# Attention scores and maxima as fp32 row tiles of TensorE, maxima two batches ahead, products by halves of the heads

**Profile.** One profiled execution on the slowest core, in us unless ns is written; L12 is line 12 of the kernel. 1 busy time (PEld: TensorE's weight loads), 2 busy tenths in 40 slices (PEclk: granted clock), 3 DMA queues, 4 the chain that ended last, 5 costly groups with the idle time before them and its releaser, 6 DMA issues.

```text
span 347.5 us, 9685 instructions
## 1 busy us (share of the span) xinstructions
PE 263.7 (76%) x3273; PEld 195.8 (56%) x3273; DVE 224.1 (64%) x564; ACT 134.5 (39%) x286; POOL 109.0 (31%) x120
## 2 busy tenths in 40 slices
PE   0930285079999999898989897721299999999993
PEld 0520263027676757575666566511198888888882
DVE  0849878164576868778686878778346466466442
ACT  1007325305464736554564635220033333333330
POOL 5816735400233232141223333020312423323212
PEclk9985559568999999999999999965579999999998
DMA  5795000250140513223241201110221221211100
GB/s 158 233 354 246 0 2 19 57 151 12 23 160 24 164 43 89 108 78 132 55 158 28 62 23 37 50 40 19 60 62 49 71 62 47 84 53 47 55 8 3
DMA packets 13913, 27.18 MB, mean 78 GB/s; under 512 B 6115, under 2 KB 8643, under 8 KB 12597
## 3 DMA queue, kind: packets, MB, share of 16 engines
q1 hardware_dynamic: 11700, 20.60, 18.6%
q0 software_dynamic: 2176, 6.07, 5.8%
HBM read 21.26 MB, written 5.89 MB: 78 GB/s over the span
## 4 chain that ended last, share of the span: by engine, by line
PE 51%; DVE 20%; DMA 13%; issue 7%; SPq 4%; POOL 3%; ACT 1%; DVEq 0%; POOLq 0%; ACTq 0%
DMA stk<-scr 7%; PE bank L1284 7%; PE bank L1401 5%; PE bank L1415 5%; PE bank L1403 4%; PE bank L1402 4%; PE bank L1417 3%; PE bank L1416 3%; PE bank L1215 3%; DMA h_txt<-tok_tab,ids_sb 3%; PE bank L1248 2%; DVE shared L868 2%; PE bank L1216 2%; PE bank L1223 2%; POOL h_txt L443 2%
## 5 line engine op out<-in xcount | busy, mean ns | idle before, releaser
L722 ACT ACTIVATE junk<-bank,col 128x128 f32<-128x128 f32 x112 | 32.0, 368 | 78.5 <-PE bank L1403 78.5
L525 POOL TENSOR_TENSOR wl<-shared,wh 128x1024 f16<-128x1024 f32 (+1 forms) x16 | 34.0, 2128 | 68.7 <-ACT wh L664 68.7
L1401 PE MATMUL bank<-probs,wh 128*128 128x128 f16 x224 | 47.4, 226 | 1.3 <-DVE probs L1093 1.2
L1403 PE MATMUL bank<-probs,wl 128*128 128x128 f16 x224 | 47.2, 225 | 0.0
L1402 PE MATMUL bank<-probs,wh 128*128 128x128 f16 x224 | 47.2, 225 | 0.0
L640 ACT ACTIVATE probs<-bank,lnp 128x495 f32<-128x495 f32 (+1 forms) x48 | 29.8, 622 | 38.1 <-PE bank L1255 37.7
L876 DVE TENSOR_REDUCE mx_a<-bank 128x4 f32<-128x512 f32 x32 | 22.0, 688 | 19.5 <-PE bank L1216 19.5
L559 POOL DMA_INDIRECT shared<-tokrows,from_rows x14 | 14.9, 1065 | 61.8 <-DVE shared L1100 36.7
L1254 PE MATMUL bank<-nm,sel 128*37 128x37 bf16 (+1 forms) x256 | 31.7, 208 | 0.0
L1255 PE MATMUL bank<-stk,shared 128*37 128x37 f16 (+1 forms) x256 | 31.5, 208 | 0.0
L1415 PE MATMUL bank<-wh,probs 128*128 x112 | 30.7, 274 | 0.8 <-DVE probs L1109 0.3
(11 more groups left out here) (178 smaller groups left out, 666.4 us busy)
## 6 DMA issues: line engine op xcount, KB each, us to landing
shared<-w_exp SPq DMA_DIRECT2D x8, 1024.0 KB, 6.5
stk<-scr SPq DMA_DIRECT2D x32, 82.5 KB
tokrows<-rows SPq DMA_DIRECT2D x8, 256.0 KB, 2.0
scr<-parts SPq DMA_DIRECT2D x32, 41.2 KB
rb<-rows_b SPq DMA_DIRECT2D x1, 1026.0 KB, 12.9
shared<-w_small SPq DMA_DIRECT2D x1, 1024.0 KB, 9.6
shared<-patches SPq DMA_DIRECT2D x3, 296.0 KB, 4.3
shared<-w_patch SPq DMA_DIRECT2D x3, 256.0 KB, 5.0
```

The lines of the kernel that those rows point to most:

```text
L525: pool.tensor_tensor(wl[k][:, bass.ds(n * HN, HN)], wst[par][:, k * HN:(k + 1) * HN], wh[k][:, bass.ds(n * HN, HN)], ALU.subtract).then_in ...
L722: act.activation(gf[:, n, :], hidden[par][n // 4][:, (n % 4) * P:(n % 4 + 1) * P], ACT.Gelu, bias=col[:, bass.ds(e * KF + (6 + n), 1)], sc ...
L1401: mm(o, wh[k][:, bass.ds(at, P)], xs[par][:, 0, k, :], start=k == 0, stop=False)
L1403: last = mm(o, wl[k][:, bass.ds(at, P)], xs[par][:, 0, k, :], start=False, stop=k == K2 - 1)
```

**Timings so far.**

| | before |
|---|---|
| time, median of 3 runs | 347.39 us (346.01 to 347.96) |
| the profiled execution's own time | 349.38 us |
| its span | 347.5 us |
| TensorE matmul busy (PE) | 263.7 us (76%) |
| TensorE weight loads busy (PEld) | 195.8 us (56%) |
| VectorE busy (DVE) | 224.1 us (64%) |
| ScalarE busy (ACT) | 134.5 us (39%) |
| GpSimd busy (POOL) | 109.0 us (31%) |
| granted TensorE clock, share of full speed, mean | 0.893 |
| instructions | 9685 |

**Computes.**

```python
def attn(x):                        # x: (8, 165, 256), after layernorm
    Q, K, V = proj(Wq, bq), proj(Wk, bk), proj(Wv, bv)      # (8, 16, 165, 16)
    Q, K = rope(Q), rope(K)         # real = cos * even - sin * odd, the odd places are zero
    scores = einsum("bhqd,bhkd->bhqk", Q, K) / sqrt(16)
    scores = where(causal, scores, -1e10)
    att = softmax(scores)
    y = einsum("bhqk,bhkd->bhqd", att, V)
    return y.reshape(8, 165, 256) @ Wo.T + bo

def ffn(x):                         # one of 4 experts for each token
    e = argmax(softmax(x @ Wg + bg))
    return (gelu(x @ W1[e] + b1[e]) @ W2[e] + b2[e])
```

**Patch.** Queries and keys stay in fp32 as VectorE's rotation leaves them (`rot`, three buffers); their split, the scratch and the stacked tiles are gone. ScalarE makes four copies of the keys, each with one head of every four left non-zero (`keys_by_head`), and a 32-row tile of TensorE holds four heads: the four row tiles write to four banks, `bS`. Maxima use 32-row by 64-column tiles in three query groups (64, 128 and 165 keys) and are found for batch t + 2 during batch t; `maxima_rows` turns them so that four rows of 32 hold the maximum's high and low bf16 parts. The scores come in two stages, `scores_last` (the last 37 keys of all heads, and all queries of one head in four) and `scores` (the other three heads in four). Products and normalising go by halves of eight heads in banks `bY`. The masks cover only the last 64 or the first 128 queries, the exponentials lose their constant bias, and the loops over batches are unrolled. Values are projected one batch ahead instead of two, queries and keys three instead of two. The order of the engines' queues follows `batch`.

```diff
@@ ScalarE
+            def keys_by_head(b):
+                act.wait_ge(rope.sem, rope.at(b))
+                if b >= 3:
+                    act.wait_ge(sps.sem, sps.at(b - 3))
+                for j in range(GRP):
+                    act.activation(kz[b % 3][:, j, :], rot[b % 3][:, 1, :], ACT.Identity, bias=zero[:, :],
+                                   scale=headmask[:, j:j + 1]).then_inc(kz_ok.sem, 1)
...
+            def exps_last(b):
+                act.wait_ge(sps.sem, sps.at(b, "b"))
                 act.wait_ge(yps.sem, yps.at(b - 1))
+                act.activation(pr.rearrange("p (r j) n -> p r j n", r=GRP)[:, :, GRP - 1, :], banks[:, S0:S0 + GRP, 0:T],
+                               ACT.Exp, bias=zero[:, :], scale=SC).then_inc(ex.sem, 1)
+                act.activation(pr2[0:Q2, :, :].rearrange("p (r j) n -> p r (j n)", r=GRP),
+                               banks[0:Q2, S0:S0 + GRP, T:T + GRP * Q2],
+                               ACT.Exp, bias=zero[0:Q2, :], scale=SC).then_inc(ex.sem, 1)
+
+            def exps(b):
+                act.wait_ge(sps.sem, sps.at(b, "a"))
+                for r in range(GRP):
+                    act.activation(pr[:, GRP * r:GRP * r + GRP - 1, :],
+                                   bS[r][:, 0:(GRP - 1) * T].rearrange("p (j n) -> p j n", j=GRP - 1),
+                                   ACT.Exp, bias=zero[:, :], scale=SC).then_inc(ex.sem, 1)
...
+            def batch(t):
+                if t >= 1:
                     turned(t - 1)
+                exps_last(t)
+                if t + 1 < B:
+                    maxima_high(t + 1)
+                if t + 2 < B:
+                    keys_by_head(t + 2)
+                exps(t)
+                if t + 1 < B:
+                    v_rows(t + 1)
+                for half in w_halves[2 * t + 1:2 * t + 3]:
+                    w_split(*half)
@@ VectorE
-            def rope_low(b, par, half):
...
-            def spread(b, par, half):
...
-                for h in range(GRP):
-                    v.tensor_scalar(kv[:, :, h, :], stk[par][:, 1, :, :], headmask[:, h:h + 1], None, ALU.mult)\
-                     .then_inc(kz_ok.sem, 1)
...
+            def scores_of(n, heads, at=0):
+                return banks[:, S0:S0 + GRP, at:at + heads * n].rearrange("p r (e n) -> p r e n", e=heads)
+
+            def group_maxima(b, g, name, keys, at):
+                v.tensor_reduce(mx_b[:, GRP * g:GRP * g + GRP, :], scores_of(keys, 2, at), AX.X, ALU.max)\
+                 .then_inc(mx.sem, 1)
+
+            def maxima(b):
+                dve.wait_ge(mps.sem, mps.at(b, "a"))
+                group_maxima(b, 0, "a0", QB, 0)
+                group_maxima(b, 1, "a1", P, 2 * QB)
+
+            def maxima_last(b):
+                dve.wait_ge(mps.sem, mps.at(b, "b"))
+                group_maxima(b, 2, "b", T, 0)
...
+            def normalise(b, half):
+                dve.wait_ge(yps.sem, yps.at(b, f"y{half}"))
+                v.reciprocal(rden[:, half, :], bY[half][:, T:2 * T]).then_inc(ynorm.sem, 1)
+                dve.wait_ge(ynorm.sem, ynorm.at(b, f"r{half}"))
+                v.tensor_tensor(yn[:, half, :], bY[half][:, 0:T], rden[:, half, :], ALU.mult).then_inc(ynorm.sem, 1)
...
+            def batch(t):
+                if t + 2 < B:
                     rotate(t + 2, 0)
+                    rotate(t + 2, 1)
+                if t >= 1:
                     turned(t - 1)
+                if t + 1 < B:
+                    maxima_low(t + 1)
+                if t >= 2:
+                    gate(t - 2, 0, t % 2, t - 2)
...
+                if t >= 1:
+                    text(t - 1)
...
+                normalise(t, 0)
+                if t + 2 < B:
+                    maxima(t + 2)
+                normalise(t, 1)
+                if t + 2 < B:
+                    maxima_last(t + 2)
@@ TensorE
+            def query_group(b, q0, keys, at):
+                for u in range(2):
+                    for r in range(GRP):
+                        last = mm(bS[r][QB * u:QB * u + QB, at:at + 2 * keys], rot[b % 3][group(r), 0, q0:q0 + QB],
+                                  kz[b % 3][group(r), 2 * u:2 * u + 2, 0:keys], start=False, stop=True,
+                                  skip_group_check=True)
+                return last
+
+            def later_keys(r, keys, at, start):
+                mm(bS[r][:, at:at + 2 * keys].rearrange("p (e n) -> p e n", e=2)[:, :, keys - QB:keys], identb,
+                   mask_b.unsqueeze(1).to_broadcast([P, 2, QB]), start=start, stop=False, skip_group_check=True)
+
+            def maxima(b):
                 pe.wait_ge(kz_ok.sem, kz_ok.at(b))
+                for r in range(GRP):
+                    if b >= 2:
+                        pe.wait_ge(ex.sem, ex.at(b - 2, f"a{r}"))
+                    elif b == 1:
+                        pe.wait_ge(mx.sem, mx.at(0, "b"))
+                    later_keys(r, QB, 0, True)
+                    later_keys(r, P, 2 * QB, False)
+                query_group(b, 0, QB, 0)
+                query_group(b, QB, P, 2 * QB).then_inc(mps.sem, 1)
+
+            def maxima_last(b):
+                pe.wait_ge(mx.sem, mx.at(b, "a1"))
+                for r in range(GRP):
+                    later_keys(r, T, 0, True)
+                query_group(b, QB0, T, 0).then_inc(mps.sem, 1)
...
+            def less_maximum(o, b, r, j, keys, queries):
+                return mm(o, sel[group(r), j, 0:keys.stop - keys.start], nm[b % 2][group(r), queries], start=False, stop=False,
+                          skip_group_check=True)
+
+            def dots(o, b, r, j, keys, queries):
+                return mm(o, kz[b % 3][group(r), j, keys], rot[b % 3][group(r), 0, queries], start=False, stop=True,
+                          skip_group_check=True)
...
+            def scores_last(b):
+                pe.wait_ge(nm_lo.sem, nm_lo.at(b))
+                if b + 1 < B:
+                    pe.wait_ge(mx.sem, mx.at(b + 1, "b"))
                 else:
+                    pe.wait_ge(ex.sem, ex.at(b - 1))
+                for r in range(GRP):
+                    mm(bS[r][:, 0:P], identb, mask_t, start=True, stop=False, skip_group_check=True)
+                    mm(bS[r][:, T:T + GRP * Q2], identb, mask_t2.unsqueeze(1).to_broadcast([P, GRP, Q2]), start=False,
+                       stop=False, skip_group_check=True)
+                for part in (less_maximum, dots):
+                    for r in range(GRP):
+                        part(bS[r][:, 0:T], b, r, GRP - 1, early, every)
+                for j in range(GRP):
+                    for part in (less_maximum, dots):
+                        for r in range(GRP):
+                            last = part(bS[r][0:Q2, T + j * Q2:T + (j + 1) * Q2], b, r, j, late, late)
                 last.then_inc(sps.sem, 1)
 
+            def scores(b):
+                pe.wait_ge(ex.sem, ex.at(b, "d"))
+                for r in range(GRP):
+                    mm(bS[r][:, 0:(GRP - 1) * T].rearrange("p (j n) -> p j n", j=GRP - 1)[:, :, 0:P], identb,
+                       mask_t.unsqueeze(1).to_broadcast([P, GRP - 1, P]), start=True, stop=False, skip_group_check=True)
+                for j in range(GRP - 1):
+                    for part in (less_maximum, dots):
+                        for r in range(GRP):
+                            last = part(bS[r][:, j * T:(j + 1) * T], b, r, j, early, every)
+                last.then_inc(sps.sem, 1)
...
+            def batch(t):
+                scores_last(t)
+                if t + 1 < B:
                     maxima_rows(t + 1)
+                    project_v(t + 1)
...
+                scores(t)
+                if t >= 1:
+                    text_output(t - 1)
+                products(t, 0)
+                if t + 2 < B:
+                    maxima(t + 2)
+                products(t, 1)
+                if t + 2 < B:
+                    maxima_last(t + 2)
+                if t + 3 < B:
...
+                    project(t + 3, 0)
+                    project(t + 3, 1)
...
+            project(0, 0)
+            project(0, 1)
...
+            project_v(0)
+            project(1, 0)
+            project(1, 1)
+            maxima(0)
+            maxima_last(0)
+            transpose_txt(1)
+            maxima_rows(0)
+            maxima(1)
+            maxima_last(1)
+            project(2, 0)
+            project(2, 1)
             pe.wait_ge(sel_ok, 1)
+            for t in range(B):
+                batch(t)
```

More of the change, by code:

```diff
@@ L169, in program @@
         rot_b = sb("rot_b", [P, 2, T], f32)
-        rot = sb("rot", [P, 2, T], f32)
+        rot = [sb(f"rot{i}", [P, 2, T], f32) for i in range(3)]
         typd, ptype = (t[:, :, :].rearrange("p a n -> p (a n)")[:, 0:D] for t in (rot_a, rot_b))
-        parts = [sb(f"parts{i}", [P, 2, 2, T], f16) for i in range(2)]
-        stk = [sb(f"stk{i}", [P, 2, GRP, T], f16) for i in range(2)]
         probs = sb("probs", [P, HEADS * T], f32)
@@ L239, in program @@
```

(213 more changed lines are left out.)

382 lines of the change are left out of this document (141 added, 241 removed).

**Effect.** Faster: a run takes 4.7% less time than it did.

The changed kernel takes 331.56 us (median), against 347.67 us for the kernel before in the same series: a ratio of 0.9532, 95% interval 0.9482 to 0.9582. That is a gain of 16 us; the time lies within the range given, but the gain is about half of the 30 us that were forecast. Of the four executions three took 330.41 to 331.71 us and one, in a slow state of which no profile was kept, 473.61 us; the ratio leaves that one out. The profiled execution has a span of 329.8 us.

A forecast was written before the change was run, and what follows sets the result against it. TensorE was taken to set the pace of the attention batches. A gain of 2.5 us a batch, 20 over eight, plus 10 at the start made 30 us, with the expert stage unchanged: 317 us, range 299 to 335.

The forecast's parts named there:

- TensorE sets the pace of a batch: From about 53 to 228 us, TensorE was said to set the pace, at 19.3 us a batch, with VectorE staying below.
- The trip of queries and keys through DRAM: Before the first scores at 78.15 us: of roughly 15 us that the trip and its spreading take, 10 counted as gained.
- The products by halves: Products in each batch: 8 heads at a time instead of 3 should cut near 4.5 us to about 3.2.
- The maxima: Maxima in each batch: masks of fewer keys and eight small tiles at once should cut 4.0 us to about 3.0.
- The scores: Scores in each batch: almost no gain, about 0.3 us, as fp32 passes and four row tiles at once roughly cancel.
- The charge of 1 us: In each batch: one set of four banks passing between scores, exponentials and maxima was charged 1 us.
- 1 us of waits that fall away: In each batch: the waits for the landing of the stacked tiles, about 1 us, should go.
- The way to a slower kernel: Scores and maxima: row tiles running one after another add about 4 and 2 us a batch, giving 365 us; slower 0.09.
- the silent one: End of the attention: no term of its own; the gain was taken as 2.5 us a batch, 20 over eight.

**Why the prediction was right in direction, and its gain nearly twice the measured one.**

The forecast was 317 us, with a range of 299 to 335; 331.6 us were measured. The main cause of the gain is that TensorE needs less time for a batch of the attention: 15.34 us instead of 19.32 in the middle, and 27.2 us over the seven batches from the first to the last scores. It hangs on four 32-row tiles running at once: with the same matmuls of the scores issued one row tile after another, the seven batches took 23.1 us more and the time went from 331.6 to 353.1 us (one run), over the kernel before. The main cause of the shortfall is that 16.6 us were lost in the last stretch, where VectorE stood 14.2 us for slow stores of image rows; with those stores in two pieces the kernel took 321.6 us.

That the time lies within the range is partly luck. Two errors of opposite sign met: the batches gained more than forecast (27.2 us over seven, where 2.5 us each would make 17.5), and the end lost 16.6 us that no term of the sum held.

Step by step:

- That TensorE sets the pace of a batch held. It stays the main holder of the chain after the change, with VectorE's reciprocal and maxima between the products as the second.
- The trip of queries and keys through DRAM: 10 us were counted at the start, 7.35 were measured (first scores at 70.80 us instead of 78.15). The forecast took the 10 out of "roughly 15 us" from the first scratch transfer at 57.89 us on; in the trace the first product of the maxima starts at 69.27 us, so trip and spreading take 11.4 us there. With the transfers alone taken out of the kernel before, the first scores came 4.9 us earlier, the seven batches took 1.5 us less, and the whole gained 1.3%. It was right to count the trip as the smaller part.
- The products by halves: 4.5 to 3.2 us was forecast, 4.62 to 3.1 measured. The maxima: 4.0 to 3.0 forecast, 3.78 to 2.46 measured. Both were about right.
- The scores were the mis-sized term of the sum: "almost nothing, about 0.3" was forecast, 1.66 us a batch measured (5.35 to 3.69). The forecast set four row tiles against fp32's passes as a draw. For the dots that is what the trace shows: four heads took 0.29 us before and take 0.32 us now. It left out the subtraction of the maxima, which is bf16 and has no second pass: four took 0.29 us and take 0.08 us now, some 0.8 us a batch. The last 37 keys gave another 0.46 us and the masks, over fewer queries, 0.33 us. With 1.66 in place of 0.3, the forecast's 2.5 us a batch becomes 3.9, near the 3.98 measured; turning the maxima and the projections grew by 0.5 us that the forecast did not hold, and maxima and products gained 0.5 us more than it said.
- The charge of 1 us for handing one set of four banks between scores, exponentials and maxima, set against 1 us of waits that fall away, held: text output and waits take 1.95 us a batch, before 1.93.
- The way to a slower kernel that the forecast named, row tiles one after another, did not come about in the kernel. Put there by order alone, for most of the dots, it cost 21.5 us.
- The step that failed is the silent one: that the end of the attention would stay as it was. The forecast summed eight equal batches and did not ask what the new order does in the last two. Before, the second image tile's residual came at 213.84 us, 14.8 us after the first tile's stores had begun to be issued at 199.03, so their 10 us of landing were hidden. After, VectorE gates the first image tile, which lets its stores go, shortly ahead of the residual of the second, on the same in-order engine and with one buffer. The stores were issued from 182.97 us on and VectorE was ready for the residual at 185.94; it ran at 194.19. The same happened to the third tile, for 5.96 us. The normalising of the last batch stood behind the first wait, so TensorE stood too. With the stores in 32 and 5 rows the stretch shortened by 14.0 us. The remaining 2.7 us over the kernel before were not taken further apart; that they are the cost of the new order is not shown.

The slow landing was not new: the kernel before shows the same 26 GB/s at a DMA share of 0.07 from 205 to 210 us, after its image stores were issued, under busy engines. A faster stretch and a new order uncovered a transfer that had been free.

How the 3.98 us of a batch divide among scores, maxima and products is read from the timelines; only the order of the scores' row tiles was tested by a run.

**What to carry to other kernels.**

When a change reorders work, sum the steady state, then walk through the last repetition by itself: ask of each single buffer how long its store has between two uses, before and after. A shorter batch or a new order can turn a hidden transfer into a wait, as here, and an engine that works in order hands that wait to all that stands behind it. Size every kind of matmul in a stage by itself: here the dots in fp32 stayed as they were, and the bf16 subtractions beside them gained. The fp32 matmuls on row tiles paid only because consecutive instructions went to different tiles; the order of the loop is part of the design.

**What the hardware showed besides.**

The granted clock ahead of the first scores differs between executions of nearly the same instructions. Windows of 60 to 70 us, first of the kernel as changed, then of the one with split stores, which differ only in stores that come much later:

```profile
60.00:70.00 10.00, 6.44 (x109) 4.42 (x110) 5.35 (x7) 3.76 (x6) 2.12 (x1) 1.00 0.01 2
```

```profile
60.00:70.00 10.00, 7.29 (x86) 5.06 (x94) 4.05 (x6) 3.58 (x5) 2.12 (x1) 0.59 0.01 2
```

In the first TensorE has its 2.4 GHz level throughout, in the second mostly 1.2 GHz, after a similarly light load in the ten microseconds before (6.26 and 5.96 us busy), and the first scores come 3.6 us later. The last projections ahead of the first scores, the same 24 matmuls in both, show it in the chains of waits:

```profile
69.01 1.84 PE banks L1119 x24
```

```profile
71.13 3.43 PE banks L1120 x24
```

So two executions of the same start can differ by several microseconds through the clock alone.

Some VectorE operations took several times longer while GpSimd worked. In the kernel before without the trip, the four spreads of the first batch overlap a GpSimd subtraction (start us, length us; the 394 ns of each elsewhere would make 1.6 us):

```profile
59.77 5.02 DVE L864 TENSOR_SCALAR shared<-stk,cf 128x660 f16<-128x660 f16 x4
```

```profile
60.25 4.36 POOL L521 TENSOR_TENSOR wl<-shared,wh 128x1024 f16<-128x1024 f32 x2 [1.90 <-ACT wh L660]
```

The same is seen once on the chain of the kernel as changed, where two operations on `yT` took 2.06 us beside 4.21 us of the same GpSimd line, and 0.68 us elsewhere. In the kernel before, where the same four spreads start after that subtraction has ended, they took 1.30 us. That the two engines hinder one another is read from the overlap alone; no run here took GpSimd's work away. The Trainium skill says in "SBUF — State Buffer", section "Who interferes with whom", that some VectorE operations and GpSimd's exclude one another for a whole instruction; that the spreads end at 64.79 us, just after GpSimd's work at 64.61, agrees.
